# Mixture-of-experts language-model layer: the down-projection of each expert with activations stationary and weights moving, and its bias loaded spread over the partitions

## The chip, the cores and the metric

The kernel runs on 1 core of one Trainium2 chip. The metric is the device time of one execution in microseconds, and lower is better. Three runs of the kernel before gave 678.63, 682.59 and 689.67 us; the median is 682.59 us.

## The reference

The input is 2 x 2048 token ids, so 4096 tokens of 256 features. An embedding in two factors is followed by one attention block and then by a mixture of 48 experts in which each expert chooses its own 128 tokens. Only the last part is touched by the change:

```
logits = xf @ Wr.T
vals, idx = jax.lax.top_k(logits.T, cap)          # 48 experts, cap = 128 tokens each
w = jax.nn.softmax(vals, axis=-1)
xg = xf[idx]
h = gelu(jnp.einsum('ecd,esdm->ecsm', xg, W1) + b1[:, None])
y = jnp.einsum('ecsm,esmk->ecsk', h, W2) + b2[:, None]
y = y.reshape(E, cap, D) * w[..., None]
out = jnp.zeros_like(xf).at[idx.reshape(-1)].add(y.reshape(-1, D))
```

An expert has 4 sub-blocks (s). In each, a token's 256 features go to 256 hidden values (W1), through a GELU, and then to 64 of the 256 outputs (W2). Everything is float32, and both biases are non-zero.

## The kernel before, in words

The program has four stages: embedding and attention, the output projection with the router logits, the choice of tokens by VectorE, and the expert stage. The change is in the expert stage, which walks over 48 experts. Each engine has its own hand-written order and they meet at semaphores.

TensorE, for expert e (`expert`, line 844): `tokens_transpose(e + 1)` turns the 128 x 256 gathered tokens of the next expert (2 transposes, L797); `up(e, half 0)` and `up(e, half 1)` do the up-projection (L807), each 8 matmuls with a 128 x 128 piece of W1 stationary and 128 tokens moving; between the two halves stand `turn(e - 2)` (L828) and either `spread_rows` (L835, even e) or `fold` (L841, odd e); at the end comes `down(e - 1)` (L820). `down` has 8 matmuls with a 128 x 64 piece of W2 stationary and the activations of 128 tokens moving. So its result has features on the partitions; v = 0 and 1 write partitions 0 to 63 and 64 to 127. The trace shows every float32 matmul that is not a transpose as two weight loads and two matmuls (x16 for 8).

ScalarE does the GELUs (L1053), which also add b1. VectorE, at its step e, reads the result of `down(e - 2)` with b2 added per partition (`yT_copy`, L1319, two of 128 x 128), copies the turned tokens of e + 1 (L1312), and scales the result that TensorE has turned back with the routing weight (`y_out`, L1327). For an odd expert it then adds what `fold` left in PSUM (L1332): the contribution of the even expert to rows that both experts hold. `later_rows` and `same_rows` (L1336 to L1346) find those rows.

GpSimd issues, with indirect DMAs, the gather of each expert's tokens (`fetch`, L564) and the addition of each result to the output in DRAM (`add_out`, L578), four y buffers deep. A pair of additions is issued only when both additions of the pair before it have landed (`e_out`).

SyncE loads the weights: 12 slots, each 1 MB of W1 (L333) and 256 KB of W2 (L334) for one expert. The first 12 are loaded while VectorE chooses the tokens, and expert 0 waits for all of them (`e_w_first`). Afterwards slot s is loaded again once `down` of its expert is done (`e_yT`), 12 experts ahead.

Of the kernel before, what the change touches and what calls it, by code (L numbers as in the profile page):

```python
# [30 lines left out]
P = 128  # L31
# [4 lines left out]
ALU = mybir.AluOpType  # L36
# [13 lines left out]
def tower_kernel(nc, ids, A, B, WqT, WkT, WvT, WoT, bqkv, bo, WrT, W1, b1T, W2, b2T, out):  # L50
    RANK, E = B.shape
    NX, _, EW = W1.shape
    T = ids.shape[0] * ids.shape[1]
# [3 lines left out]
    NH2 = E // P  # L57
# [4 lines left out]
    SUB = 4  # L62
    MID = EW // (NH2 * SUB)
    MH = MID // P
    KO = E // SUB
# [3 lines left out]
    G = CH // 8  # L69
# [7 lines left out]
    with ctx:  # L77
        def sb(name, shape, dt=F32):
            return ctx.enter_context(nc.sbuf_tensor(name, shape, dt))

        def sem(name):
            return ctx.enter_context(nc.semaphore(name))


        big = sb("big", [P, 4 * P * G])
# [5 lines left out]
        WN = EW + SUB * MH * KO  # L91
        WS = 12
        w_slot = [big[:, s * WN:(s + 1) * WN] for s in range(WS)]
        y_t = sb("y_t", [P, NH2, NB, H, P])
        work = sb("work", [P, 5760])
        ident = sb("ident", [P, P])
# [29 lines left out]
        prob_xn = sb("prob_xn", [P, 8 * E])  # L126
# [14 lines left out]
        res_sb, h2_sb, xn2 = (v.rearrange("p (k n e) -> p k n e", k=2, n=2) for v in (res_sb, h2_sb, xn2))  # L141
        xn2T = prob_xn[:, 4 * E:8 * E].rearrange("p (k h t) -> p k h t", k=2, h=NH2)
        bo_sb, _ = carve(b_sb, 0, E)
        logits, at = carve(work, at, S)
        LP = 64 + NX
        att0, at = carve(work, at, 2 * E)
# [14 lines left out]
        b2_sb, at = carve(y_flat, at, NX * NH2)  # L161
# [34 lines left out]
        yT_sb, at = carve(work, at, E)  # L196
# [72 lines left out]
        t_lg = sem("t_lg")  # L269
        t_lg_sb = sem("t_lg_sb")  # L270
        s_b1 = sem("s_b1")
        s_b2 = sem("s_b2")

        c_pad = sem("c_pad")
        c_cand = sem("c_cand")
# [27 lines left out]
        e_h = sem("e_h")  # L303
        e_act = sem("e_act")
        e_yT = sem("e_yT")
        e_yT_sb = sem("e_yT_sb")
        e_y = sem("e_y")
        e_y_sb = sem("e_y_sb")
        e_out = sem("e_out")
        s_spare = sem("s_spare")  # L310
# [20 lines left out]
        def load_weights(eng, e, slot, done):  # L331

            eng.dma_start(slot[:, 0:EW], W1[bass.ds(e, 1), :, :].rearrange("a p n -> (a p) n")).then_inc(done, 16)  # L333
            eng.dma_start(slot[:, EW:WN], W2[bass.ds(e, 1), :, :].rearrange("a p n -> (a p) n")).then_inc(done, 16)  # L334

        def is_last(c):
            return isinstance(c, int) and c == NC + 1
# [18 lines left out]
        def _(sp):  # L356
# [88 lines left out]

            sp.wait_ge(t_att, NT // 2)
            sp.dma_start(b1_sb[:, :], b1T).then_inc(s_b1, 16)
            sp.dma_start(b2_sb[:, :], b2T).then_inc(s_b2, 16)

            with sp.Fori(0, WS) as s:  # L450
                load_weights(sp, s, big[:, bass.ds(s * WN, WN)], e_w_first)

            with sp.Fori(0, NX // WS - 1) as i:
                for s in range(WS):
                    e = i * WS + s
                    new = sp.snap(e + WS)
                    sp.wait_ge(e_yT, e + 1)
                    load_weights(sp, new, w_slot[s], e_w[s])
            sp.wait_ge(e_out, 16 * NX)


# [128 lines left out]
        def _(pe):  # L590
# [220 lines left out]
            def down(e, k, s):  # L811

                w2 = w_slot[s][:, EW:WN].rearrange("p (s m k) -> p s m k", s=SUB, m=MH)
                pe.wait_ge(e_act, 2 * e + 2)
                wait_from_first(pe, e_y_sb, e - 1)
                for h in range(NH2):
                    for mh in range(MH):
                        for v in range(2):
                            ss = 2 * h + v
                            last = pe.matmul(bank[2 + k][KO * v:KO * v + KO, h * P:(h + 1) * P], w2[:, ss, mh, :],  # L820
                                             act[:, k, MH * ss + mh, :], start=(mh == 0), stop=(mh == MH - 1))
                last.then_inc(e_yT, 1)

            def turn(e, k):

                pe.wait_ge(e_yT_sb, 2 * e + 2)
                for h in range(NH2):
                    last = pe.transpose(bank[2 + k][:, E + h * P:E + (h + 1) * P], yT_sb[:, h * P:(h + 1) * P], ident[:, :])  # L828
                last.then_inc(e_y, 1)

            def spread_rows(e, pair):

# [11 lines left out]
            def expert(e, s, w_use, more=True):  # L844


                first = isinstance(e, int)
                if more:
                    tokens_transpose(e + 1, (s + 1) % 2, (s + 1) % 4)
                pe.wait_ge(e_xgT_sb, e + 1)  # L850
                if isinstance(w_use, int) and w_use == 0:
                    pe.wait_ge(e_w_first, 32 * WS)
                else:
                    pe.wait_ge(e_w[s], 32 * w_use)
                up(e, s % 2, s, 0)
                if not (first and e < 2):
                    turn(e - 2, s % 2)
                if s % 2 == 0:
                    spread_rows(e, (WS // 2) * w_use + s // 2)
                elif not (first and e < 3):  # L860
                    fold(e - 3, (s - 3) % WS, (WS // 2) * w_use + (s - 1) // 2 + 1)
                up(e, s % 2, s, 1)
                if not (first and e < 1):
                    down(e - 1, (s + 1) % 2, (s - 1) % WS)
# [9 lines left out]
            turn(NX - 2, 0)  # L874
            down(NX - 1, 1, WS - 1)
            turn(NX - 1, 1)
            fold(NX - 2, WS - 2, NX // 2)


# [185 lines left out]
        def _(dve):  # L1065
# [248 lines left out]
            def yT_copy(e, k):  # L1314

                dve.wait_ge(e_yT, e + 1)
                wait_from_first(dve, e_y, e)
                for h in range(NH2):
                    dve.tensor_scalar(yT_sb[:, h * P:(h + 1) * P], bank[2 + k][:, h * P:(h + 1) * P],  # L1319
                                      b2_sb[:, bass.ds(NH2 * e + h, 1)], None, ALU.add).then_inc(e_yT_sb, 1)  # L1320

            def y_out(e, k, s, pair):

                dve.wait_ge(e_y, e + 1)
# [24 lines left out]
            dve.wait_ge(s_b2, 16)  # L1349
            xgT_copy(0, 0)  # L1350
            for e in range(8):
                if e >= 2:
                    yT_copy(e - 2, e % 2)
                xgT_copy(e + 1, (e + 1) % 2)
                if e % 2 == 0:
                    later_rows(e)
                if e >= 2:
                    y_out(e - 2, e % 2, (e + 2) % 4, (e - 2) // 2)
                if e % 2 == 0:
                    same_rows(e, e // 2, e // 2 % 2)  # L1360
            with dve.Fori(2, NX // 4 - 1) as i:
                for s in range(4):
                    e = 4 * i + s
                    yT_copy(e - 2, s % 2)
# [3 lines left out]
                    y_out(e - 2, s % 2, (s + 2) % 4, 2 * i + s // 2 - 1)  # L1368
                    if s % 2 == 0:
                        same_rows(e, 2 * i + s // 2, s // 2)  # L1370
            for e in range(NX - 4, NX + 2):
                yT_copy(e - 2, e % 2)
# [4 lines left out]
                y_out(e - 2, e % 2, (e + 2) % 4, (e - 2) // 2)  # L1377
                if e < NX and e % 2 == 0:
                    same_rows(e, e // 2, e // 2 % 2)

# [35 lines left out]
```

## Time and profile before

| | |
|---|---|
| median of 3 runs | 682.59 us (678.63 to 689.67) |
| the profiled execution's own time | 679.63 us |
| its span, first to last instruction | 677.8 us |
| mean granted TensorE clock | 0.938 |
| busy: PE, PEld, DVE, ACT, POOL | 561.6, 448.9, 320.4, 277.1, 245.6 us |
| expert stage: first L807 at, last POOL issue at | 400.0 us, 669.5 us |

PE is TensorE's matmul row and PEld its weight-load row, which overlaps PE. A matmul's duration holds its way through the array, so neighbours overlap in time, and what one costs in a stream is the distance between starts, or a group's share of the chain of waits divided by its count. Clock 1.00 in a window stands for 2.4 GHz and 0.50 for 1.2 GHz.

### The profile page before, as it was taken

What the parts mean: (1) busy time and instruction counts of PE and PEld (TensorE: products, weight loads), DVE (VectorE), ACT (ScalarE), POOL (GpSimd) and SP (SyncE); (2) the same over time, 40 slices, a digit from 0 to 9 for tenths busy, and PEclk for the clock granted to TensorE, in tenths of its full rate; (3) what the DMA queues carried; (4) which work ended last, traced back from release to release, by engine and by line L of the source; (5) the groups of instructions that cost most, each with busy time, mean ns of one, the idle gap of its engine ahead of it and who ended that gap; (6) DMA issues with size and microseconds to landing.
All of it is one profiled execution on the core that took longest, in us unless ns stands there. A gap on an engine that the chain in (4) does not pass through costs nothing.

```text
span 677.8 us, 15334 instructions
## 1 busy us (share of the span) xinstructions
PE 561.6 (83%) x5348; PEld 448.9 (66%) x5348; DVE 320.4 (47%) x853; ACT 277.1 (41%) x643; POOL 245.6 (36%) x242
## 2 busy tenths in 40 slices
PE   1388699998899988899920069999999999999993
PEld 0133576566567656766610059999999999999992
DVE  4542435537263530577799933333343333334332
ACT  2133446565554644354420014444444444444441
POOL 7555023445212111433400033443535354436522
PEclk9888899999999989999975559999999999999998
DMA  3137513564626344357689715999998999894322
GB/s 105 23 105 203 141 56 103 148 130 108 173 62 170 93 125 112 101 182 233 220 282 418 291 47 183 282 284 286 273 296 279 285 294 292 273 288 74 55 29 24
DMA packets 97389, 120.77 MB, mean 178 GB/s; under 512 B 58688, under 2 KB 79040, under 8 KB 91200
## 3 DMA queue, kind: packets, MB, share of 16 engines
q1 hardware_dynamic: 81920, 90.25, 41.3%
q0 software_dynamic: 15424, 29.90, 18.6%
q8 instruction: 31, 0.51, 0.3%
q14 instruction: 14, 0.11, 0.1%
HBM read 88.66 MB, written 31.46 MB: 177 GB/s over the span
## 4 chain that ended last, share of the span: by engine, by line
PE 64%; DVE 9%; DMA 7%; issue 6%; SPq 6%; ACT 4%; POOL 3%; POOLq 0%; DVEq 0%; ACTq 0%
PE att_ps L807 25%; PE bank L820 7%; PE att_ps L642 7%; PE bank L624 5%; PE bank L680 5%; DVE y_t L1229 3%; PE att_ps L662 3%; DMA big<-qkv_dram 3%; DMA qkv_dram<-work 3%; PE bank L797 3%; SPq L384 3%; SPq L378 2%; POOL rows_sb L475 2%; PE att_ps L744 2%; PE bank L828 1%
## 5 line engine op out<-in xcount | busy, mean ns | idle before, releaser
L807 PE MATMUL att_ps<-work,big 128*128 128x128 f32 x1536 | 189.4, 277 | 0.0
L807 PEld LDWEIGHTS att_ps<-work,big 128*128 128x128 f32 x1536 | 183.3, 194 | 1.4 <-issue 0.2
L1053 ACT ACTIVATE work<-att_ps,y_t 128x128 f32<-128x128 f32 x384 | 109.8, 369 | 150.1 <-PE att_ps L807 150.1
L578 POOL DMA_INDIRECT out<-work,y_t x48 | 76.0, 1583 | 133.6 <-DMA out<-work,y_t 70.2
L624 PE MATMUL bank<-work 128*128 128x512 f32 x192 | 93.2, 612 | 0.5 <-ACT work L898 0.5
L491 POOL DMA_DIRECT2D qkv_dram<-work x48 | 27.4, 571 | 158.7 <-ACT work L911 103.4
L564 POOL DMA_INDIRECT work<-xn_dram,y_t x48 | 47.6, 991 | 73.6 <-DVE y_t L1290 55.2
L1319 DVE TENSOR_SCALAR work<-bank,y_t 128x128 f32<-128x128 f32 x96 | 29.3, 347 | 92.5 <-PE bank L820 90.2
L662 PE MATMUL att_ps<-big,prob_t 128*32 128x64 f32 x1024 | 55.6, 398 | 5.4 <-ACT prob_t L930 5.4
L662 PEld LDWEIGHTS att_ps<-big,prob_t 128*32 128x32 f32 x1024 | 48.8, 149 | 15.7 <-issue 7.8
L624 PEld LDWEIGHTS bank<-work 128*128 128x128 f32 x192 | 34.8, 197 | 32.0 <-issue 30.4
L642 PE MATMUL att_ps<-big 128*32 128x64 f32 x1024 | 46.4, 370 | 10.2 <-DMA big<-qkv_dram 10.2
L642 PEld LDWEIGHTS att_ps<-big 128*32 128x32 f32 x1024 | 43.8, 177 | 16.1 <-issue 10.7
L1327 DVE TENSOR_SCALAR work<-bank,y_t 128x256 f32<-128x256 f32 x48 | 23.2, 484 | 62.6 <-PE bank L828 58.9
L820 PE MATMUL bank<-work,big 128*64 128x128 f32 x768 | 52.5, 279 | 0.0
L820 PEld LDWEIGHTS bank<-work,big 128*64 128x64 f32 x768 | 40.9, 136 | 5.8 <-issue 0.2
L1077 DVE BATCH_NORM_STATS2 bn<-work 128x6 f32<-128x256 f32 x64 | 24.3, 422 | 40.1 <-ACT work L889 39.5
L911 ACT ACTIVATE work<-bank,bqkv_sb 128x512 f32<-128x512 f32 x32 | 31.1, 973 | 29.6 <-PE bank L624 24.4
L475 POOL DMA_INDIRECT rows_sb<-A,ids_sb x32 | 37.9, 1183 | 10.6 <-issue 9.3
L523 POOL TENSOR_TENSOR work<-work,b_sb 128x512 f32<-128x512 f32 x16 | 22.6, 1417 | 42.1 <-DMA out<-work 27.6
L1090 DVE TENSOR_SCALAR work<-work,mean_var,rstd 128x256 f32<-128x256 f32 x64 | 33.9, 576 | 1.2
L1128 DVE COPY prob_xn<-att_ps 128x512 f32<-128x512 f32 x16 | 11.9, 743 | 40.1 <-PE att_ps L662 40.0
(143 smaller groups left out, 681.1 us busy)
## 6 DMA issues: line engine op xcount, KB each, us to landing
big<-W SPq DMA_DIRECT2D x48, 1024.0 KB, 5.9
qkv_dram<-work POOLq DMA_DIRECT2D x48, 256.0 KB, 2.8
big<-qkv_dram SPq DMA_DIRECT2D x192, 64.0 KB, 2.7
big<-W SPq DMA_DIRECT2D x48, 256.0 KB, 8.0
work<-h_dram SPq DMA_DIRECT2D x16, 256.0 KB, 3.0
out<-work SPq DMA_DIRECT2D x16, 256.0 KB, 3.0
xn_dram<-work SPq DMA_DIRECT2D x16, 256.0 KB, 2.2
h_dram<-work POOLq DMA_DIRECT2D x28, 128.0 KB
```

The costliest lines, as they stand in the source:

```text
L475: pool.indirect_dma_start(out=rows_sb[:, k, :], out_offset=None, in_=A, in_offset=bass.IndirectOffsetOnAxis(ap=ids_sb[:, t:t + 1], axis=0) ...
L564: pool.indirect_dma_start(out=xg[:, e % 4, :], out_offset=None, in_=xn_dram, in_offset=bass.IndirectOffsetOnAxis(ap=tok_idx[:, e:e + 1], a ...
L578: pool.indirect_dma_start(out=out, out_offset=bass.IndirectOffsetOnAxis(ap=rows, axis=0), in_=y_sb[:, e % 4, :], in_offset=None, compute_o ...
L624: last = pe.matmul(bank[2 + n % 2][:, :], wqkv_sb[:, n // 2, h, f:f + P], xnT[:, cp, h, :], start=(h == 0), stop=(h == NH2 - 1))
L642: last = pe.matmul(att_ps[32 * q:32 * q + 32, 2 * cp + half, at:at + 4 * H], q_op[:, :, g], k_bd[cp][:, :, g], start=True, stop=True)
L662: last = pe.matmul(att_ps[32 * q:32 * q + 32, 2 * cp + half, at:at + 4 * D], prob_t[:, half, be, 2 * q + a, :, :].rearrange("p b h -> p (b ...
L680: last = pe.matmul(bank[2 + k][:, n * E:(n + 1) * E], att_sb[k][:, h, n, :], wo_sb[:, h, :], start=(h == 0), stop=(h == NH2 - 1))
L807: last = pe.matmul(h_bank[2 * k + half][:, q * P:(q + 1) * P], w1[:, h, ss, mh * P:(mh + 1) * P], xgT[:, k, h * P:(h + 1) * P], start=(h = ...
L820: last = pe.matmul(bank[2 + k][KO * v:KO * v + KO, h * P:(h + 1) * P], w2[:, ss, mh, :], act[:, k, MH * ss + mh, :], start=(mh == 0), stop ...
L911: sc.activation(to, of, ACT.Identity, bias=bqkv_sb[:, n:n + 1]).then_inc(s_qkv_sb, 1)
L1053: last = sc.activation(act[:, k, n, :], h_bank[2 * k + half][:, q * P:(q + 1) * P], ACT.Gelu, bias=b1_sb[:, bass.ds(e * SUB * MH + n, 1)])
L1090: last = dve.tensor_scalar(dst[:, n, :], src[:, n, :], mean_var[:, k, n, 0:1], rstd[:, n:n + 1], ALU.subtract, ALU.mult)
```

## The change

`down` now has the activations stationary (128 x 128) and a 128 x 64 piece of W2 moving. The result has the tokens on the partitions and all 256 features in a row. `turn` is gone, and so are `yT_copy` and the buffer between. The bias b2 can no longer be a value per partition, so it is loaded for each expert as its 256 values repeated on all 128 partitions (128 KB), in 12 slots of its own. VectorE adds it, then scales (even expert) or scales and adds the fold in one instruction (odd expert). SyncE issues the bias load behind the weight loads of the same expert and waits for `e_y_b`. VectorE's loop has 12 experts in its body instead of 4, since each slot has its own address.

```
+        b2_in_big = (4 * P * G - WS * WN) // E
+        b2_slot = [big[:, WS * WN + s * E:WS * WN + (s + 1) * E] if s < b2_in_big else
+                   prob_xn[:, (s - b2_in_big) * E:(s - b2_in_big + 1) * E] for s in range(WS)]
...
-            sp.dma_start(b2_sb[:, :], b2T).then_inc(s_b2, 16)
...
+            eng.dma_start(b2_slot[s], b2[bass.ds(e, 1), :].to_broadcast([P, E])).then_inc(done, 16)
...
+            for s in range(WS):
+                load_bias(sp, s, s, e_w_first)
...
                     sp.wait_ge(e_yT, e + 1)
                     load_weights(sp, new, w_slot[s], e_w[s])
+                    sp.wait_ge(e_y_b, e + 1)
+                    load_bias(sp, new, s, e_w[s])
...
-                for h in range(NH2):
+                for ss in range(SUB):
                     for mh in range(MH):
-                        for v in range(2):
-                            ss = 2 * h + v
-                            last = pe.matmul(bank[2 + k][KO * v:KO * v + KO, h * P:(h + 1) * P], w2[:, ss, mh, :],
-                                             act[:, k, MH * ss + mh, :], start=(mh == 0), stop=(mh == MH - 1))
+                        last = pe.matmul(bank[2 + k][:, KO * ss:KO * ss + KO], act[:, k, MH * ss + mh, :], w2[:, ss, mh, :],
+                                         start=(mh == 0), stop=(mh == MH - 1))
                 last.then_inc(e_yT, 1)
-
-            def turn(e, k):
-
-                pe.wait_ge(e_yT_sb, 2 * e + 2)
-                for h in range(NH2):
-                    last = pe.transpose(bank[2 + k][:, E + h * P:E + (h + 1) * P], yT_sb[:, h * P:(h + 1) * P], ident[:, :])
-                last.then_inc(e_y, 1)
...
-                    pe.wait_ge(e_w_first, 32 * WS)
+                    pe.wait_ge(e_w_first, 48 * WS)
                 else:
-                    pe.wait_ge(e_w[s], 32 * w_use)
+                    pe.wait_ge(e_w[s], 48 * w_use)
                 up(e, s % 2, s, 0)
-                if not (first and e < 2):
-                    turn(e - 2, s % 2)
...
-                dve.tensor_scalar(y_sb[:, s, :], bank[2 + k][:, E:2 * E], sel_w[:, bass.ds(e, 1)], None,
-                                  ALU.mult).then_inc(e_y_sb if k == 0 else e_y_w, 1)
-                if k == 1:
+                dve.tensor_tensor(y_sb[:, s, :], bank[2 + k][:, 0:E], bias, ALU.add).then_inc(e_y_b, 1)
+                dve.wait_ge(e_y_b, e + 1)
+                if k == 0:
+                    dve.tensor_scalar(y_sb[:, s, :], y_sb[:, s, :], sel_w[:, bass.ds(e, 1)], None, ALU.mult
+                                      ).then_inc(e_y_sb, 1)
+                else:
                     dve.wait_ge(e_fold, pair + 1)
-                    dve.wait_ge(e_y_w, pair + 1)
-                    dve.tensor_tensor(y_sb[:, s, :], bank[1][:, E:2 * E], y_sb[:, s, :], ALU.add).then_inc(e_y_sb, 1)
+                    dve.scalar_tensor_tensor(y_sb[:, s, :], y_sb[:, s, :], sel_w[:, bass.ds(e, 1)], bank[1][:, E:2 * E],
+                                             ALU.mult, ALU.add).then_inc(e_y_sb, 1)
```

On TensorE, in the program order of the expert stage, two experts of the kernel before read as follows (an even one, then an odd one; 64x128 is stationary columns 64, moving columns 128; xN counts matmuls, not their two passes):

```order
L797 MATMUL bank0<-ident,work 128x128 x2
L807 MATMUL att_ps<-work,big 128x128 x8
L828 MATMUL bank2<-ident,work 128x128 x2
L835 MATMUL bank1<-work,y_t 128x128
L807 MATMUL att_ps<-work,big 128x128 x8
L820 MATMUL bank3<-work,big 64x128 x8
L797 MATMUL bank0<-ident,work 128x128 x2
L807 MATMUL att_ps<-work,big 128x128 x8
L828 MATMUL bank3<-ident,work 128x128 x2
L841 MATMUL bank1<-work 128x256
L807 MATMUL att_ps<-work,big 128x128 x8
L820 MATMUL bank2<-work,big 64x128 x8
```

The same two experts on TensorE in the changed kernel (L804 is the transpose of the tokens, L814 the up-projection, L833 and L839 `spread_rows` and `fold`, L825 `down`):

```order
L804 MATMUL bank0<-ident,work 128x128 x2
L814 MATMUL att_ps<-work,big 128x128 x8
L833 MATMUL bank1<-work,y_t 128x128
L814 MATMUL att_ps<-work,big 128x128 x8
L825 MATMUL bank3<-big,work 128x64 x8
L804 MATMUL bank0<-ident,work 128x128 x2
L814 MATMUL att_ps<-work,big 128x128 x8
L839 MATMUL bank1<-work 128x256
L814 MATMUL att_ps<-work,big 128x128 x8
L825 MATMUL bank2<-big,work 128x64 x8
```

The two transposes between the halves of the up-projection are gone, `down` keeps its place and its count, and its columns have changed places. On SyncE, the loads of one expert in the loop of the changed kernel:

```order
L333 ISA [waits e_yT]
L333 DMA big<-W 128x2048
L334 ISA
L334 DMA big<-W 128x512
L338 ISA [waits e_y_b]
L338 DMA prob_xn<-b 128x256
```

The third load and its wait are new, and the weight loads of the next expert stand behind that wait.

## Rows read from the trace of the kernel before

**Rows 1.** The page, 40 slices of the span: TensorE and DMA busy.

```profile
PE   1388699998899988899920069999999999999993
...
DMA  3137513564626344357689715999998999894322
```

**Rows 2.** Windows, 440 to 600 us: busy (x count) per engine, clock, DMA share, GB/s.

```profile
440.00:600.00 160.00, 160.00 (x1569) 150.77 (x1568) 61.27 (x188) 66.32 (x232) 70.59 (x55) 1.00 0.93 284
```

**Rows 3.** Chain of waits, one expert from 551 us: start us, us on the chain, what.

```profile
551.32 0.22 PE bank L828 x2
551.53 0.43 PE bank L841 x2
551.97 1.78 PE att_ps L807 x16
553.75 1.02 PE bank L820 x16
554.78 0.37 PE bank L797 x2
555.14 1.79 PE att_ps L807 x16
```

**Rows 4.** Single lines: duration ns min/median/max, first and last start us, forms.

```profile
L820 PEld LDWEIGHTS bank<-work,big x768: 132/137/137, 410.4 to 666.6; 128*64 128x64 f32 x192
...
L807 PEld LDWEIGHTS att_ps<-work,big x1536: 186/192/337, 400.0 to 663.4; 128*128 128x128 f32 x192
L807 PE MATMUL att_ps<-work,big x1536: 272/275/421, 400.2 to 663.5; 128*128 128x128 f32 x192
...
L841 PE MATMUL bank<-work x48: 379/380/382, 419.1 to 668.2; 128*128 128x256 f32 x48
```

**Rows 5.** Timeline of TensorE at clock 0.50: start us, us, engine, line, shapes.

```profile
392.68 0.55 PEld L783 LDWEIGHTS att_ps<-y_t 128*128 128x128 f32 x2
392.76 0.63 PE L783 MATMUL att_ps<-y_t 128*128 128x48 f32 x2
...
393.11 0.55 PEld L784 LDWEIGHTS att_ps<-y_t 128*128 128x128 f32 x2
...
400.00 3.54 PEld L807 LDWEIGHTS att_ps<-work,big 128*128 128x128 f32 x16
...
403.42 0.55 PEld L835 LDWEIGHTS bank<-work,y_t 128*128 128x128 f32 x2
```

**Rows 6.** Windows around the start of the expert stage, columns as in rows 2.

```profile
380.00:385.00 5.00, 0.00 (x0) 0.00 (x0) 5.00 (x5) 0.00 (x0) 0.00 (x0) 0.50 0.94 379
385.00:390.00 5.00, 0.00 (x0) 0.00 (x0) 3.72 (x7) 0.00 (x0) 0.00 (x0) 0.50 0.03 11
...
395.00:405.00 10.00, 6.56 (x29) 6.06 (x30) 3.55 (x14) 1.30 (x2) 5.83 (x6) 0.50 0.27 79
```

**Rows 7.** Timeline of POOL, first additions of two neighbouring pairs: start, us, [idle before].

```profile
574.62 1.59 POOL L578 DMA_INDIRECT out<-work,y_t  x1 [5.20 <-DMA out<-work,y_t]
577.82 1.59 POOL L578 DMA_INDIRECT out<-work,y_t  x1 [0.30 <-issue]
587.48 1.59 POOL L578 DMA_INDIRECT out<-work,y_t  x1 [6.78 <-DMA out<-work,y_t]
```

**Rows 8.** Waits, 400 us to the end: total us, times, longest us.

```profile
DVE work L1327 <- DMA out<-work,y_t: 3.7, 3, 1.3
```

**Rows 9.** Timeline of the last two experts: start us, us, engine, line.

```profile
663.74 1.09 PE L820 MATMUL bank<-work,big 128*64 128x128 f32 x16
...
667.06 0.61 DVE L1319 TENSOR_SCALAR work<-bank,y_t 128x128 f32<-128x128 f32 x2 [0.55 <-PE bank L820]
667.57 1.55 POOL L578 DMA_INDIRECT out<-work,y_t  x1 [3.09 <-DMA out<-work,y_t]
...
668.79 0.42 DVE L1332 TENSOR_TENSOR work<-bank,work 128x256 f32<-128x256 f32 x1
669.49 1.55 POOL L578 DMA_INDIRECT out<-work,y_t  x1 [0.38 <-DVE work L1332]
```

More of the change, by code:

```diff
@@ L47, in wait_from_first, with tower_kernel @@
     eng.wait_ge(sem, count)
-def tower_kernel(nc, ids, A, B, WqT, WkT, WvT, WoT, bqkv, bo, WrT, W1, b1T, W2, b2T, out):
+def tower_kernel(nc, ids, A, B, WqT, WkT, WvT, WoT, bqkv, bo, WrT, W1, b1T, W2, b2, out):
     RANK, E = B.shape
@@ L143, in tower_kernel @@
         bo_sb, _ = carve(b_sb, 0, E)
+        b2_slot = [big[:, WS * WN + s * E:WS * WN + (s + 1) * E] if s < b2_in_big else
+                   prob_xn[:, (s - b2_in_big) * E:(s - b2_in_big + 1) * E] for s in range(WS)]
+        assert WS - b2_in_big <= 4
         logits, at = carve(work, at, S)
@@ L160, in tower_kernel @@
         topiT, at = carve(y_flat, at, P)
-        b2_sb, at = carve(y_flat, at, NX * NH2)
         b1_sb, at = carve(y_flat, at, NX * SUB * MH)
@@ L195, in tower_kernel @@
         act = act.rearrange("p (k s t) -> p k s t", k=2, t=P)
-        yT_sb, at = carve(work, at, E)
         y_sb, at = carve(work, at, 4 * E)
@@ L271, in tower_kernel @@
         s_b1 = sem("s_b1")
-        s_b2 = sem("s_b2")
         c_pad = sem("c_pad")
@@ L305, in tower_kernel @@
         e_yT = sem("e_yT")
-        e_yT_sb = sem("e_yT_sb")
-        e_y = sem("e_y")
+        e_y_b = sem("e_y_b")
         e_y_sb = sem("e_y_sb")
@@ L334, in load_weights, with load_bias @@
             eng.dma_start(slot[:, EW:WN], W2[bass.ds(e, 1), :, :].rearrange("a p n -> (a p) n")).then_inc(done, 16)
+        def load_bias(eng, e, s, done):
+            eng.dma_start(b2_slot[s], b2[bass.ds(e, 1), :].to_broadcast([P, E])).then_inc(done, 16)
         def is_last(c):
@@ L873, in _ @@
                 expert(NX - WS + s, s, NX // WS - 1, more=s < WS - 1)
-            turn(NX - 2, 0)
             down(NX - 1, 1, WS - 1)
-            turn(NX - 1, 1)
             fold(NX - 2, WS - 2, NX // 2)
@@ L1312, in xgT_copy, with y_out @@
                 dve.tensor_copy(xgT[:, k, :], bank[0][:, 0:E]).then_inc(e_xgT_sb, 1)
-            def yT_copy(e, k):
+            def y_out(e, k, s, pair, bias):
                 dve.wait_ge(e_yT, e + 1)
[L1317 to L1324, printed above, removed]
                 if not (isinstance(e, int) and e < 4):
                     dve.wait_ge(e_out, 16 * 2 * (pair - 1))
-                dve.tensor_scalar(y_sb[:, s, :], bank[2 + k][:, E:2 * E], sel_w[:, bass.ds(e, 1)], None,
-                                  ALU.mult).then_inc(e_y_sb if k == 0 else e_y_w, 1)
-                if k == 1:
+                dve.tensor_tensor(y_sb[:, s, :], bank[2 + k][:, 0:E], bias, ALU.add).then_inc(e_y_b, 1)
[4 more added lines that the diff above has]
+                else:
                     dve.wait_ge(e_fold, pair + 1)
-                    dve.wait_ge(e_y_w, pair + 1)
-                    dve.tensor_tensor(y_sb[:, s, :], bank[1][:, E:2 * E], y_sb[:, s, :], ALU.add).then_inc(e_y_sb, 1)
+                    dve.scalar_tensor_tensor(y_sb[:, s, :], y_sb[:, s, :], sel_w[:, bass.ds(e, 1)], bank[1][:, E:2 * E],
+                                             ALU.mult, ALU.add).then_inc(e_y_sb, 1)
             def later_rows(e):
@@ L1347, in same_rows @@
                                          tok_f[:, bass.ds(e, 1)], ALU.mult, ALU.add).then_inc(e_red, 1)
-            dve.wait_ge(s_b2, 16)
             xgT_copy(0, 0)
-            for e in range(8):
-                if e >= 2:
-                    yT_copy(e - 2, e % 2)
+            for e in range(WS):
                 xgT_copy(e + 1, (e + 1) % 2)
@@ L1357, in _ @@
                 if e >= 2:
-                    y_out(e - 2, e % 2, (e + 2) % 4, (e - 2) // 2)
+                    y_out(e - 2, e % 2, (e + 2) % 4, (e - 2) // 2, b2_slot[e - 2])
                 if e % 2 == 0:
                     same_rows(e, e // 2, e // 2 % 2)
[L1361 to L1364, printed above, removed]
+            with dve.Fori(1, NX // WS - 1) as i:
+                for s in range(WS):
+                    e = WS * i + s
                     xgT_copy(e + 1, (s + 1) % 2)
@@ L1367, in _ @@
                         later_rows(e)
-                    y_out(e - 2, s % 2, (s + 2) % 4, 2 * i + s // 2 - 1)
+                    y_out(e - 2, s % 2, (s + 2) % 4, (WS // 2) * i + s // 2 - 1, b2_slot[(s - 2) % WS])
                     if s % 2 == 0:
-                        same_rows(e, 2 * i + s // 2, s // 2)
-            for e in range(NX - 4, NX + 2):
-                yT_copy(e - 2, e % 2)
+                        same_rows(e, (WS // 2) * i + s // 2, s // 2 % 2)
+            for e in range(NX - WS, NX + 2):
                 if e + 1 < NX:
@@ L1376, in _ @@
                     later_rows(e)
-                y_out(e - 2, e % 2, (e + 2) % 4, (e - 2) // 2)
+                y_out(e - 2, e % 2, (e + 2) % 4, (e - 2) // 2, b2_slot[(e - 2) % WS])
                 if e < NX and e % 2 == 0:
@@ L1407 @@
         "W2": c(W2.reshape(NX, SUB, MID // P_, P_, K).transpose(0, 3, 1, 2, 4)).reshape(NX, P_, -1),
-        "b2T": c(np.asarray(L0_ffn_b2).reshape(-1, P_).T),
+        "b2": c(np.asarray(L0_ffn_b2).reshape(NX, -1)),
     }
```

## Prediction

> **What bounds the kernel now.** I read the slices of the page first: TensorE is at 9 tenths from slice 25 to the end, and the DMA engines are at 9 tenths for most of the same stretch [rows 1]. Either could be the bound, so the windows come next: from 440 to 600 us TensorE is busy 160.00 of 160 us at clock 1.00 (2.4 GHz), VectorE 61 us, and the DMA share is 0.93 [rows 2]. The chain of waits decides: in the expert stage it is made of TensorE groups alone, end to end [rows 3]. One expert there is 1.79 (up, half 0) + 0.22 (turn) + 0.22 or 0.43 (spread or fold) + 1.78 (up, half 1) + 1.02 (down) + 0.37 (tokens) = 5.4 or 5.6 us, 5.5 in the mean, 11.0 for a pair. So what TensorE pays or saves per expert counts in full, 48 times, and VectorE's work is worth nothing as long as it stays in time.
>
> **The transposes that go.** `turn` has 0.22 us on the chain per expert [rows 3]. Gain 0.22.
>
> **The turned down-projection.** It keeps its 8 matmuls, 16 passes in the trace. What changes is what a pass loads and what it streams. From the durations: 64 columns of weights take 137 ns and 128 take 192, so 0.86 ns a column, 55 ns for 64 and 110 for 128. A moving operand of 128 columns takes 275 ns and one of 256 takes 380, so 0.82 ns a column, 53 ns for 64 and 105 for 128 [rows 4].
> - Before: load 64 (55 ns), stream 128 (105 ns), and a pass costs 1.02/16 = 64 ns on the chain [rows 3], less than its stream: passes that write the two halves of the partitions overlap.
> - After: load 128 (110 ns), stream 64 (53 ns). No two passes can overlap in the array now, since each fills all 128 columns. The question is whether a pass costs the load or the stream. The trace has such a shape, 128 stationary with 48 moving, at clock 0.50: two passes start 0.43 us after the two before them, 215 ns a pass. At the same clock the up-projection, 128 with 128 moving, has 16 passes from 400.00 to 403.42, 214 ns a pass [rows 5]. Nearly three times the stream, and the same price: the load paces both. At clock 1.00 the up-projection's pass is 1.79/16 = 112 ns [rows 3], so I take 112 ns: down = 16 x 0.112 = 1.79 us against 1.02, cost 0.77.
> - Bounds: from below two half-clock loads, 215/2 = 107 ns, 1.72 us, cost 0.70. If the stream paced it, 16 x 0.053 = 0.85 us, a gain of 0.17; if load and stream added up, 16 x (0.110 + 0.053) = 2.61 us, cost 1.59. I take the rows with the shape nearest to the new one, which exclude both of these at clock 0.50; neither is shown at clock 1.00, so both are rivals below.
>
> The Trainium skill ("TensorE: Matmul & The Clock Gate", section "LDWEIGHTS (loading the stationary operand)") puts a weight load at its columns divided by 1.2, whatever the rows: 107 ns for 128. That speaks against this change, and with it the sum would be the low end, 16 x 0.107 = 1.71 us. The trace agrees within 3 ns (110). The same page (Part 3, "What overlaps and what doesn't") says that a load overlaps matmuls in flight only when their row groups differ. In both kernels all passes use all rows, so by that rule load and stream would add up. The trace disagrees for the up-projection: 110 + 105 would be 215 ns, and a pass is 112 at clock 1.00.
>
> **Per expert**: 0.77 - 0.22 = +0.55 us; with the low end 0.70 - 0.22 = +0.48.
>
> **How often.** `turn` and `down` of experts 0 to 45 stand before or inside the steady chain: 46 x 0.55 = 25.3 us (22.1 with the low end). The last two experts end in another chain [rows 9]: from the start of `down(46)` at 663.74 to the last POOL issue at 669.49 are 5.75 us. In it POOL's addition of expert 46 waits until 667.57 for the landing of the pair before, and issues for 1.55, so the addition of 47 can't be issued before about 669.4 on that scale, however early its data is. On TensorE two downs of 1.79 end at +3.58, the fold of 46 adds 0.6, and one VectorE instruction of about 0.5 and POOL's 0.28 follow: ready at +5.0. So the last issue stays at about +5.7, and the tail costs and gives nothing.
>
> **VectorE.** Per pair there go four L1319 (0.61 for two), two L1327 of 0.48 and one L1332 of 0.42, and there come two additions of PSUM and SBUF (0.42 each, as L1332), one scaling from SBUF and one scale-and-add, between 0.3 and 0.6 each [rows 9]. About 2.6 us a pair become 1.8: less, and off the chain. The add no longer waits for `turn`; it is done some 1.5 us after `down`. Cost and gain 0.
>
> **The bias loads.** First the twelve before expert 0. The DMA engines are at 0.94 until 385 and at 0.03 after that, and the first L807 starts at 400.0 [rows 5, 6]: 15 us are idle. A load of 128 KB in 128 rows of 1 KB has the shape of a gather; six of these between 395 and 405 take 0.27 x 10 = 2.7 us of all engines, 0.45 each [rows 6]. Twelve cost 5.4 us, at twice the price 11, and both fit. Cost 0; if the cover were gone, 5.4. Then one per expert: the engines are busy 0.93 x 5.5 = 5.1 us per expert, with the bias 5.6, and an expert now lasts 5.5 + 0.55 = 6.05: the share stays at 0.92. So the slower TensorE makes room for the added bytes. SyncE's new wait for `e_y_b` holds the weight loads of the next expert behind it, but these are released by the next `e_yT`, 6 us after the last, and the wait ends about 1.5 us after it. Loads run 12 experts ahead, 66 us. Cost 0.
>
> **Sum.** 679.6 + 25.3 = 704.9 us, against the profiled execution's own time (span 677.8 and 1.8 around it); 701.7 with the low end. The profiled one lies 3.0 us below the median of the three runs, so a median could also come out at 708. I forecast 705.
>
> **Rivals.**
> 1. *The stream sets the pace* (faster). With 64 moving columns a pass would cost 53 ns at full clock: -0.17 - 0.22 = -0.39 us per expert, 46 times, -17.9: 662 us. For it: half the columns stream through. Against: the 48-column passes at 215 ns [rows 5].
> 2. *The weight loader runs further ahead.* If loads and streams were only bound by their own sums over an expert, the loader would need (32 + 16 + 2 + 2) x 0.107 = 5.6 us against 5.5 now: +0.1 x 46, some 684 us. Against: in steps of one kind the chain always shows the price of a single pass, and the down-projection streams only half of what it loads, with nothing left over from the up-projection, whose loads are as long as its streams [rows 4].
> 3. *The chain of additions into DRAM takes over* (slower still). A pair of additions starts only after the pair before has landed. First additions at 574.62 and 587.48 are 12.9 us apart [rows 7], over TensorE's 11.0 of a pair; POOL is behind there and VectorE already waited for it 3.7 us in total [rows 8]. TensorE's pair grows to 12.1, which gives the chain room. But if the bias packets lengthen each landing by 1 us, pairs of 13 us run against 12.1 for the 18 pairs under weight loads: 0.9 x 18 = 16, less the one pair of slack in the y buffers (about 6): +10, 715 us. It decides from a landing of more than 12.1 - 4.8 = 7.3 us (4.8 is from the first issue of a pair to the end of the second, 574.62 to 579.41).
> 4. *Load and stream add up*: 1.59 - 0.22 = 1.37 per expert, +63: 743 us. This is what the second rule above would make of it; the up-projection's passes speak against it.
>
> **Chances.** Forecast 0.80, rival 1 0.04, rival 2 0.05, rival 3 0.09, rival 4 0.02. The range: the forecast's own is 700 to 709 (low end, and the median of three instead of the profiled one); downward I open it half-way to rival 2, to 694, and upward to rival 3 with 1 us to spare, 716. A measurement of this kernel tells about 2% from no change, 13.7 us. Faster is rival 1 alone, 0.04. Within 2% are rival 2 and a small part of the forecast (if the runs before come out high, as 689.67 did): 0.11. Slower: 0.85.
>
> **What would show it.** In the profile after: `down` 16 passes in 1.7 to 1.8 us on the chain, at clock 1.00; no line with two transposes between the halves; TensorE still busy all through the stage, one expert in 6.0 us; the loads' busy share up; DMA share 0.9 and the first L814 at 400 as before; VectorE's L1313 not waiting for DMA for more than a few us. It is wrong if a down pass is far from 112 ns, if TensorE shows idle time in the stage (rival 3, or weights late), or if the first L814 comes later than 400.

## The result and the profile after

The changed kernel takes 693.32 us (median of 10 runs, 690.76 to 699.74), the kernel before 679.49 us (median of 10, 675.37 to 689.67). The ratio is 1.022 with a 95% interval of 1.018 to 1.026, with the interval on both sides of 2%. The medians lie 13.8 us apart and the ratio stands for 15, since here and below it leaves out runs that are over 1.5% above the fastest of their kernel, such as the 689.67. The profiled execution took 692.22 us with a span of 690.3, against 679.63 and 677.8 before.

The windows of the changed kernel, with the columns of [rows 2] (busy and count per engine, clock, DMA share, GB/s):

```profile
385.00:390.00 5.00, 0.97 (x4) 0.62 (x4) 2.55 (x9) 0.00 (x0) 0.00 (x0) 0.50 0.24 76
...
440.00:600.00 160.00, 160.00 (x1422) 159.28 (x1421) 46.86 (x138) 62.71 (x220) 69.60 (x54) 1.00 0.96 290
```

TensorE is still busy all of the time at clock 1.00, but it gets through 1422 passes in the 160 us instead of 1569, and its weight-load row went from 150.8 to 159.3 of 160 us: the loader is full. VectorE fell from 61 to 47 us, which is worth nothing while TensorE is never idle. The DMA share went from 0.93 to 0.96.

The chain of waits of the changed kernel over two experts (L804 turns the tokens, L814 is up, L833 spread, L839 fold, L825 down):

```profile
549.56 0.23 PE bank L804 x2
549.78 1.79 PE att_ps L814 x16
551.57 0.22 PE bank L833 x2
551.79 1.79 PE att_ps L814 x16
553.58 1.73 PE bank L825 x16
555.31 0.23 PE bank L804 x2
555.54 1.79 PE att_ps L814 x16
557.32 0.43 PE bank L839 x2
557.76 1.78 PE att_ps L814 x16
559.54 1.73 PE bank L825 x16
561.27 0.23 PE bank L804 x2
```

Against [rows 3]: down 1.02 to 1.73, turn 0.22 to nothing, and the tokens' transposes 0.37 to 0.23. The pair takes 561.27 - 549.56 = 11.71 us against 11.0, so +0.35 us per expert, and 46 x 0.35 = 16.1.

The stage as a whole, from the first up-projection to the last POOL issue: 400.2 to 669.5 is 269.3 us before, 398.0 to 682.1 is 284.0 after, +14.8. Of the 16.1 some 1.2 was given back at the start, where the clock still rises: from the first pass of up to the first down are 410.4 - 400.2 = 10.2 us before and 407.0 - 398.0 = 9.0 after, with the same passes in it (the second half of the first up-projection took 2.40 us on the chain before and 1.79 after). That the stage began 2.2 us earlier lies in stages that the change doesn't touch; over all profiles here it began between 395.9 and 404.2, so I compare stage lengths where I compare single executions.

Single lines of the changed kernel (duration ns min/median/max), for [rows 4]:

```profile
L825 PEld LDWEIGHTS bank<-big,work x768: 192/192/192, 406.9 to 679.8; 128*128 128x128 f32 x192
L825 PE MATMUL bank<-big,work x768: 222/275/275, 407.0 to 679.8; 128*128 128x64 f32 x192
```

The load is the 128-column load that [rows 4] has for the up-projection, 192 ns. The matmul with 64 moving columns has the modelled duration of one with 128: that number tells nothing here, and the distance between starts does.

The waits of the changed kernel from 400 us on (total us, times, longest), for [rows 8]:

```profile
POOL out L585 <- DMA out<-work,y_t: 55.9, 15, 5.2
...
DVE work L1313 <- DMA out<-work,y_t: 2.6, 1, 2.6
```

and of the kernel before:

```profile
POOL out L578 <- DMA out<-work,y_t: 70.2, 14, 7.2
...
PEld bank L797 <- issue: 7.7, 45, 0.2
```

TensorE has no row of its own in the first view, so it waited for nothing, and POOL's additions wait less for landings than before (55.9 against 70.2 us). A landing is, here and below, the time from the end of an addition's issue on POOL to the start of the addition that waits for it. The last line is about the kernel before: its weight loader stood still 45 times, 0.17 us each, ahead of the tokens' transposes. The changed kernel has no such row. The tail of the changed kernel, for [rows 9]:

```profile
676.41 3.68 PE L825 MATMUL bank<-big,work 128*128 128x64 f32 x32
...
680.20 1.55 POOL L585 DMA_INDIRECT out<-work,y_t  x1 [3.01 <-DMA out<-work,y_t]
...
682.06 1.55 POOL L585 DMA_INDIRECT out<-work,y_t  x1 [0.30 <-issue]
```

From the start of the last two downs to the last issue are 5.65 us (5.75 before), with the landing of the pair before still in between.

### The profile page after: what moved, and what is told of

It reads as the page before. It is cut to its first block, busy times and chain, and to the rows that moved or that the text cites. A ratio compares the mean times of both kernels' runs of the same rounds, so it can differ in the third digit from the quotient of the medians.

```text
span 690.3 us, 14998 instructions
## 1 busy us (share of the span) xinstructions
PE 575.7 (83%) x5252; PEld 477.5 (69%) x5252; DVE 297.2 (43%) x781; ACT 275.4 (40%) x643; POOL 243.5 (35%) x242
## 4 chain that ended last, share of the span: by engine, by line
PE 67%; DVE 11%; DMA 6%; issue 5%; SPq 4%; POOL 3%; ACT 2%; POOLq 0%; DVEq 0%; ACTq 0%
PE att_ps L814 25%; PE bank L825 12%; PE bank L631 6%; PE att_ps L649 6%; PE bank L687 4%; PE att_ps L669 3%; DVE y_t L1223 3%; DMA qkv_dram<-work 3%; PE att_ps L751 2%; PE bank L804 2%; PE bank L613 1%; PE bank L839 1%; SPq L382 1%; SPq L388 1%; DMA big<-qkv_dram 1%
## 5 line engine op out<-in xcount | busy, mean ns | idle before, releaser
L814 PE MATMUL att_ps<-work,big 128*128 128x128 f32 x1536 | 188.5, 276 | 0.0
L814 PEld LDWEIGHTS att_ps<-work,big 128*128 128x128 f32 x1536 | 182.4, 193 | 1.2
L825 PE MATMUL bank<-big,work 128*128 128x64 f32 x768 | 90.9, 272 | 0.0
L825 PEld LDWEIGHTS bank<-big,work 128*128 128x128 f32 x768 | 89.5, 192 | 0.0
L1306 DVE COPY work<-bank 128x256 f32<-128x256 f32 x48 | 20.4, 425 | 138.0 <-PE bank L804 138.0
L482 POOL DMA_INDIRECT rows_sb<-A,ids_sb x32 | 36.0, 1125 | 10.7 <-issue 9.3
L1122 DVE COPY prob_xn<-att_ps 128x512 f32<-128x512 f32 x16 | 13.5, 843 | 42.1 <-PE att_ps L669 42.0
L1320 DVE SCALAR_TENSOR_TENSOR work<-work,y_t,bank 128x256 f32<-128x256 f32 x24 | 11.5, 480 | 36.0 <-PE bank L839 35.9
```

Of the source, the lines that this page charges most:

```text
L482: pool.indirect_dma_start(out=rows_sb[:, k, :], out_offset=None, in_=A, in_offset=bass.IndirectOffsetOnAxis(ap=ids_sb[:, t:t + 1], axis=0) ...
L814: last = pe.matmul(h_bank[2 * k + half][:, q * P:(q + 1) * P], w1[:, h, ss, mh * P:(mh + 1) * P], xgT[:, k, h * P:(h + 1) * P], start=(h = ...
L825: last = pe.matmul(bank[2 + k][:, KO * ss:KO * ss + KO], act[:, k, MH * ss + mh, :], w2[:, ss, mh, :], start=(mh == 0), stop=(mh == MH - 1))
```

## The experiments

My theory after the result: TensorE is the bound in both kernels, a pass costs its weight load once that is as long as its stream or longer, the bias loads and VectorE's order are free, and the gap that vanished ahead of the tokens' transposes belonged to the 64-column passes. Rivals: the bias loads or the additions into DRAM carry part of the +15 us; the stream sets the price; the gap belongs to the transposes' own waits.

**1. Twice the moving columns.** In the changed kernel, the W2 operand is 128 columns wide:

```
-  last = pe.matmul(bank[2 + k][:, KO * ss:KO * ss + KO], act[:, k, MH * ss + mh, :], w2[:, ss, mh, :], ...)
+  last = pe.matmul(bank[2 + k][:, P * (ss // 2):P * (ss // 2) + P], act[:, k, MH * ss + mh, :],
+                   w2f[:, P * ss:P * ss + P], ...)
```

> The changed kernel with twice the moving columns in down: 128 instead of 64 columns of the W2 slot per matmul, so that the products are partly of the wrong sub-block. Load theory: a pass stays at its load, 108 to 112 ns, down 1.73 to 1.79 us, the time within 3 us of the changed kernel. Stream theory (streaming is the price and loads hide): down doubles or at least grows by half a microsecond, 25 us or more slower.

One run: 692.79 us. The chain of waits of this kernel (L826 is down):

```profile
547.44 1.79 PE bank L826 x16
549.23 0.22 PE bank L804 x2
```

Doubling the stream costs 1.79 - 1.73 = 0.06 us per expert (1.73 is the changed kernel's), 4 ns a pass. The stream theory (rival 1 of the prediction) is out at full clock too, and so is the sum of load and stream (rival 4): 64 more streamed columns would have added 52 ns to each pass.

**2. Half the stationary columns.** In the changed kernel, `act[:, k, MH * ss + mh, 0:64]` into `bank[2 + k][0:64, ...]`, still 64 moving.

> The changed kernel with half the stationary columns in down: only tokens 0 to 63 of each expert are computed (64 stationary, 64 moving), the other half of the result is whatever the bank held. Load theory: a pass falls from 108 ns to about the load of 64 columns, 55 to 64 ns, down 0.88 to 1.02 us, the time 33 us or so under the changed kernel if the gap ahead of the tokens' transposes stays small, 27 if the gap of 0.15 us comes back (it should, if it goes with 64-column passes). Stream theory: no change, since the moving columns are the same 64.

One run: 687.82 us, so the expected time failed by over 20 us, while the pass did what was expected. The chain of waits while TensorE was still the bound:

```profile
443.79 1.07 PE bank L825 x16
444.86 0.37 PE bank L804 x2
445.23 1.79 PE att_ps L814 x16
```

and the same view a hundred microseconds later:

```profile
539.36 7.85 DMA out<-work,y_t
...
551.36 8.81 DMA out<-work,y_t
```

Half the stationary columns bring the pass from 108 to 1.07/16 = 67 ns with the same stream, so the load sets the price of a pass that loads 128 columns. The 0.37 us for the transposes came back with the 64-column loads. But a TensorE that needs less than before met another bound: the landings of the additions into DRAM (the 7.85 and 8.81 us hold 1.6 us of issuing each). Between 440 and 600 us TensorE is busy 151.0 of 160 us, and its clock, which is 1.00 there in the changed kernel, is 0.96 in the mean, so the idle time costs a little more than itself.

**3. The old operands in the changed kernel.** `down` as before, no turn, with the bias loads and VectorE's new order.

> The changed kernel with the down-projection's operands as before (64 columns of W2 stationary, 128 tokens moving, features on the partitions) and still without the transposes back, so each expert's result is added in untransposed order. Load theory (TensorE is the bound and a pass of down costs its weight load; the bias loads are free): down falls from 1.73 to 1.02 us and the tokens' transposes rise from 0.23 to 0.37, so an expert takes 5.86 - 0.57 = 5.29 us and the time is some 27 us under the changed kernel and 10 to 11 us under the kernel before (669). Rival (part of the extra time is from the bias loads or from VectorE's new order, not from down): the time stays above 675.

Measured: 682.62 us, ratio to before 1.004 (1.000 to 1.007). The chain of waits early in the stage (L827 is down):

```profile
426.10 1.02 PE bank L827 x16
427.12 0.37 PE bank L804 x2
```

Down was 1.02 and the transposes 0.37 again, 5.2 us for an expert with spread and 5.4 with fold, but the time is 13 us over the expected 669. The windows of this kernel:

```profile
440.00:600.00 160.00, 152.30 (x1476) 142.95 (x1474) 48.34 (x141) 64.99 (x228) 71.70 (x56) 0.99 0.97 302
```

and its waits from 400 us on (total us, times, longest):

```profile
POOL out L585 <- DMA out<-work,y_t: 98.1, 19, 7.1
...
DVE work L1315 <- DMA out<-work,y_t: 13.0, 11, 3.0
...
PE bank L804 <- DMA work<-xn_dram,y_t: 9.0, 5, 2.4
```

TensorE now idles 7.7 of 160 us and waits for gathered tokens, which POOL can't issue while it waits for a landing. The first additions of twelve pairs run from 464.80 to 594.42 us, 11.8 us a pair, where TensorE would need 10.6. Of the 11.8, 4.8 are POOL's issuing and 7.0 the landing, as between these two pairs:

```profile
584.44 1.59 POOL L585 DMA_INDIRECT out<-work,y_t  x1 [0.31 <-issue]
...
594.42 1.59 POOL L585 DMA_INDIRECT out<-work,y_t  x1 [7.09 <-DMA out<-work,y_t]
```

The rival of this experiment had named the bias loads and VectorE. It was neither by itself, since the next two kernels have both and reach the expected time. Whether they have a part in the chain of additions is the question of experiment 6.

**4. Two ways to relieve the chain of additions.** (a) POOL issues both gathers of a pair first, then both additions:

```
-            for e in range(NX + ahead):
-                if e < NX:
-                    fetch(e)
-                if e >= ahead:
-                    add_out(e - ahead)
+            for e in range(0, NX + ahead, 2):
+                for j in range(2):
+                    if e < NX:
+                        fetch(e + j)
+                for j in range(2):
+                    if e >= ahead:
+                        add_out(e + j - ahead)
```

> old_down_in_after (old operands in down, no transposes back) with POOL's order changed: both gathers of a pair are issued first and then both additions, so that a pair of additions costs POOL 1.59 + 0.30 + 1.59 = 3.5 us between landing and landing instead of 4.8. Chain theory (below about 11.9 us per pair the chain of additions into DRAM is the bound, not TensorE): 1.3 us less per pair while the weights load, 16 to 18 pairs, so up to 20 us faster than old_down_in_after (682.6), and at best 13, as TensorE's own 10.6 per pair takes over: 669 to 674. Rival (something else took the 13 us that were missing, such as the bias loads or VectorE's order): no change.

(b) Only half of W1 is loaded in the loop: `sp.dma_start(w_slot[s][:, 0:EW // 2], W1[..., 0:EW // 2])`.

> old_down_in_after with only the first half of W1's columns loaded for experts 12 to 47 (the other half keeps another expert's weights), so 0.5 MB less of 1.4 MB for the DMA engines per expert. Chain theory, with its cause in the shared DMA engines: landings of the additions fall from 6 to 7 us to 3 or 4 as in the unloaded part of the stage, the chain drops out, TensorE is busy throughout at 5.29 us per expert, and the time is 667 to 671. If the landings are long for a reason of their own (the additions themselves), the time stays at 680 or more.

Measured: (a) 673.36 us (ratio 0.987, 0.983 to 0.991), (b) 669.03 us (0.984, 0.980 to 0.988). Both inside what the chain theory expected. Windows of (a), then of (b):

```profile
440.00:600.00 160.00, 160.00 (x1580) 150.35 (x1579) 51.06 (x149) 69.23 (x243) 73.45 (x57) 1.00 1.01 320
```

```profile
440.00:600.00 160.00, 160.00 (x1573) 150.47 (x1573) 51.24 (x152) 68.41 (x240) 77.33 (x60) 1.00 0.86 223
```

TensorE is busy throughout in both. In (b) the timeline of POOL shows what the weight loads do to a landing:

```profile
500.46 1.59 POOL L588 DMA_INDIRECT out<-work,y_t  x1 [1.91 <-DMA out<-work,y_t]
506.25 1.59 POOL L588 DMA_INDIRECT out<-work,y_t  x1 [2.91 <-DVE work L1325]
510.96 1.59 POOL L588 DMA_INDIRECT out<-work,y_t  x1 [1.82 <-DMA out<-work,y_t]
```

The addition issued from 506.25 to 507.84 had landed by 510.96, in 3.1 us. In experiment 3 the second addition of a pair landed 4.5 to 8.4 us after its issue, 7.0 in the mean. Its pairs issue the two additions further apart than experiment 3 does, but that isn't the cause: in the kernel before, two additions issued from 612.00 and 615.20 us, after the last weight load (issued at 604.99), landed 3.2 us after the second. So the long landings come from sharing the DMA engines with the weights, and with them the chain of additions is a second bound right beside the first. It was so in the kernel before: the first additions of fifteen pairs between 450.50 and 612.00 us ran at 11.5 us a pair against TensorE's 11.0; the y buffers took that up, and POOL caught up once the loads had ended.

**5. No turn in the kernel before.** VectorE scales the untransposed result.

> The kernel before without the transposes back: VectorE scales and adds the untransposed result of the down-projection (without its bias; the bias is added into a buffer nobody reads). Load theory: 0.22 us less per expert on TensorE and nothing else, 46 to 48 times, 10 to 11 us faster than before (669). Rival (the turn is hidden, or its removal brings a new wait for the additions into DRAM): less than 4 us.

Measured: 675.75 us, ratio 0.991 (0.985 to 0.997), so 6 us instead of 10 to 11. Like experiment 3 it leaves the result untransposed. The chain of waits of this kernel shows the landings in it (`DMA out<-work,y_t` 64.0% of 545 to 557 us), and TensorE was busy 157.3 of 160 us between 440 and 600. The turn is on the path, but a part of what it gives back is lost to the chain of additions. Between this kernel and experiment 3 lie 7 us in the medians and 8.7 in the stage of the profiled executions (261.2 against 269.9), with the same work on TensorE; the latter has the bias loads and VectorE's new order.

**6. Which of the two it is.** Experiment 3 without the bias loads of the loop:

> old_down_in_after (682.6 us, bound by the chain of additions into DRAM under the weight loads) without the bias loads of the loop, so the first twelve biases serve all experts. If the bias loads lengthen the chain once it is the bound, the time falls to that of no_turn, which has the same work on TensorE and no bias loads: 674 to 677, with TensorE idle less than the 7.7 us of 160 between 440 and 600 us. If they don't matter and the difference between the two is VectorE's order, it stays at 681 or more.

The runs were 664.15, 674.16, 677.65 and one of 833.90 us at a clock of 0.65; their scatter doesn't settle it. Three of the four lie below experiment 3, as the bias loads would have it, but no interval supports that. The windows of the profiled execution (677.65 us):

```profile
440.00:600.00 160.00, 156.52 (x1527) 146.96 (x1525) 50.31 (x147) 67.27 (x236) 69.37 (x55) 0.99 0.93 286
600.00:660.00 60.00, 56.71 (x539) 53.41 (x538) 17.50 (x52) 23.05 (x81) 28.68 (x22) 0.97 0.39 74
```

TensorE idles 3.5 of 160 us instead of 7.7, but then 3.3 of 60 instead of 1.3. The stage takes 268.1 us against 269.9, and where POOL waits for a landing under weight loads that is still 7 us in the mean. So in this execution taking the bias loads away gave back 1.8 of the 8.7 us. It stays open whether the rest is VectorE's order or scatter.

**7. No bias loads in the loop of the changed kernel.**

```
-                    sp.wait_ge(e_y_b, e + 1)
-                    load_bias(sp, new, s, e_w[s])
```

> The changed kernel without the bias loads of the loop and without the wait ahead of them: the first twelve biases serve all experts, so the bias added is that of another expert from expert 12 on. Load theory: the same time as the changed kernel within 0.5% (693), TensorE 5.86 us per expert, with a DMA share some 0.08 lower between 440 and 600 us. Rival (the bias loads slow the weights or the additions into DRAM): 3 us or more faster.

Measured: 692.46 us (ratio to before 1.019, 1.013 to 1.025, against 1.022 for the changed kernel), stage 283.9 us against 284.0. DMA share 0.91 against 0.96: a bias load takes 0.05 x 5.86 = 0.29 us of the engines, not the 0.45 that I had estimated. Where TensorE is the bound, the bias loads are free. (From expert 12 on this kernel adds the bias of another expert.)

**8. The halves one after the other.** The loop over v outermost in the kernel before's `down`.

> The kernel before with the loop over v outermost in the down-projection, so that four pairs of passes write partitions 0 to 63 and then four write 64 to 127, instead of alternating pass pair by pass pair. Overlap theory (a pass costs 64 ns because neighbours write different halves): down rises from 1.02 to 16 x 0.105 = 1.7 us, about +0.7 us per expert, some 710 us. Rival (a pass of 64 stationary columns costs its load, 55 to 64 ns, whatever the order): no change. On the gap ahead of the tokens' transposes (0.37 us on the chain before, 0.23 in the changed kernel): if it belongs to the change from 64-column to 128-column passes it stays at 0.37; if it comes from instructions supplied too slowly behind passes of 64 ns it goes to 0.23.

One run: 705.86 us. The chain of waits of this kernel:

```profile
551.21 1.51 PE bank L820 x16
552.72 0.37 PE bank L797 x2
553.09 1.79 PE att_ps L807 x16
```

A pass costs 94 ns instead of 64, so alternating between the halves of the partitions is worth 30 ns a pass, 0.49 us per expert. The direction was the expected one; the price was not the full stream of 105 ns, and why it is 94 stays open. The gap stays at 0.37 behind passes of 94 ns, so a supply of instructions that is too slow behind passes of 64 ns is not its cause.

**9. The tokens' transposes between the halves of up**, first in the kernel before, then in the changed one. VectorE's `later_rows` goes ahead of its copy:

```
                 up(e, s % 2, s, 0)
...
+                if more:
+                    tokens_transpose(e + 1, (s + 1) % 2, (s + 1) % 4)
```

> The kernel before with the transposes of the next tokens moved from the start of an expert to behind the turn between the halves of the up-projection, so that the up-projection follows the down-projection directly (VectorE's diag instruction goes ahead of its copy of the tokens so that nothing waits in a circle). If the 0.15 us gap belongs to the waits or the shape of the tokens' transposes, it goes away: 5.36 us per expert, some 7 us (1%) faster, 672. If it belongs to whatever follows the 64-column passes (their shape or their pace), it moves to the first up-projection pass, and the time stays within 0.5% of before.

> The changed kernel with the tokens' transposes moved between the halves of the up-projection. Here the 0.15 us gap is absent (0.23 us on the chain for the two), so nothing is to be gained: the same time as the changed kernel within 0.5%. If moving them gains as much here as in the kernel before, the gap was misread and the gain comes from the order itself.

Measured: 682.17 us (1.004, 1.001 to 1.008) in the kernel before, 697.10 us in the changed one (1.026, 1.015 to 1.036, against 1.022). The chain of the first:

```profile
550.01 1.02 PE bank L820 x16
551.03 1.98 PE att_ps L807 x16
553.01 0.22 PE bank L828 x2
553.23 0.22 PE bank L797 x2
```

and of the second:

```profile
548.83 1.73 PE bank L825 x16
550.57 1.84 PE att_ps L814 x16
```

The transposes now cost 0.22 in both. The up-projection behind `down` costs 1.98 in the first and 1.84 in the second, where it was 1.79 in the old order: 0.05 goes with the new order, which fits both kernels being a little slower than in the old order (the second by 0.5%, just over what was expected, though the intervals overlap), and 1.98 - 1.84 = 0.14 goes with the 64-column passes, the same as 0.37 - 0.23. The idle time of the weight loader moved along: in the first kernel it stands ahead of L807, 46 times 0.17 us. So the gap moved to whatever loads 128 columns behind 64-column passes. It is in every kernel with such passes whose chain I read (before, experiments 2, 3, 8 and the first here), and in none where down loads 128.

**10. POOL's order in the kernel before.** The order of experiment 4a, both gathers and then both additions, with nothing else changed.

> The kernel before with the same order on POOL (both gathers, then both additions). TensorE is the bound there at 11.0 us per pair and never waits for POOL, so the time stays within 0.5% of before; the idle time of POOL ahead of its additions moves from the landing of the pair before to VectorE's result. If it is over 1% faster, the chain was already on the critical path before and my reading of the first profile missed it.

Measured: 677.83 us, ratio 0.997 (0.994 to 1.000). TensorE stays at 160.00 of 160 us. That is 2 us less by the ratio, with an interval from 0 to 4: the chain of additions costs the kernel before little or nothing. No version here that computes the full result clearly beats the kernel before.

## Why the prediction was right in its direction and too high in its size

- **The bound and the path.** Right: TensorE's groups alone made the chain before and after, it was never idle, and VectorE's saving of 14 us in 160 was worth nothing.
- **A down pass costs the load.** Right, and shown by experiments 1 and 2: 108 ns with 128 loaded and 64 streamed, 112 with 128 and 128, 67 with 64 and 64. The value taken for the sum, 112 ns, was the up-projection's, where load and stream are equally long; the bound from below (107) was the better one. The term "cost 0.77" measured 0.71, which is 2.8 us of the miss.
- **The turn.** Its 0.22 us left the chain, as taken.
- **The step that failed.** In "Per expert" the tokens' transposes stood at 0.37 us on both sides. They fell to 0.23, since 0.14 of it was the price of going from 64-column to 128-column passes, which the change does away with (experiments 2, 8 and 9). What the array does in that time stays open. It stood in [rows 3], 0.37 for two transposes against 0.22 for the two of the turn, and in the weight loader's 45 stops ahead of L797, and I didn't ask what made the difference. So the sum per expert was 0.71 - 0.22 - 0.14 = +0.35, not +0.55, and 46 times 0.20 is 9.2 us. The remaining 3.5 us to the 692.2 of the profiled execution are the 1.2 us of the rising clock and the 2.2 us by which the stage began earlier, in neither of which the prediction had a term.
- **The forecast and the range.** 705 was forecast. The median of ten, 693.3, lies 0.7 us below the range's lower end of 694; the measured ratio on the execution that the sum was built on gives 679.6 x 1.022 = 694.5, just inside. That it is inside is luck: the forecast's own mechanism had 700 to 709, and the range reached down to 694 only as half the way to rival 2. The chance of 0.85 for slower by over 2% was too sure for a change that came out at 2.2%.
- **Rival 2.** It is not what happened, though the time came out towards it. It wanted 5.6 us per expert from loads that run ahead, but each step kept the price of its own passes, 1.79 for up and 1.73 for down, and an expert took 5.86.
- **The bias loads, SyncE's wait, the start, the tail.** Right at a cost of 0: experiment 7, the DMA share of 0.24 from 385 to 390 us and the first L814 at 398, and a tail of 5.65 us against 5.7. The DMA share was to stay at 0.92 and was 0.96, since an expert lasts 5.86 us and not 6.05.
- **Rival 3.** It didn't take over in the changed kernel: under the weight loads its landings took 3.6 to 6.5 us where POOL waited for them, so with 4.8 of issuing a pair of additions needed at most 11.3 us against TensorE's 11.7. The 12.9 us of [rows 7] were the longest but one of fourteen distances, 11.5 in the mean. But its mechanism is real: it is the bound as soon as TensorE's pair falls to 10.6 us (experiments 3 to 5).
- **The rules.** The Trainium skill's load time ("TensorE: Matmul & The Clock Gate", "LDWEIGHTS (loading the stationary operand)") gives 107 ns for 128 columns; down measured 108, the trace agrees. For 64 columns that formula of the Trainium skill gives an estimate of 53 ns, and the pass cost 67 with 64 streamed: there the load alone isn't the whole price. The rule of the Trainium skill (same page, Part 3, "What overlaps and what doesn't") that a load overlaps matmuls in flight only with other row groups is contradicted by experiment 1. There the load of 110 ns and the stream of 105 cost 112 together, and the measurement decides.

## What to carry to other kernels

Before turning a matmul round, take the price of a pass from a row that has the new shape's load: 128 columns loaded for 64 streamed cost 108 ns where 64 loaded for 128 streamed, in alternating halves, cost 64. When a group costs more on the chain than its twin elsewhere, ask what stands in front of it: here 0.14 us belonged to the neighbour and went with it. And ask what stands just below the bound: here the turn's 0.22 us per expert, taken away alone, brought 6 us instead of 10, because the chain of additions stood there.

## What the runs showed of the hardware that I had not expected

- Going from passes that load 64 columns to ones that load 128 cost 0.14 us each time (0.37 against 0.23 us, and 1.98 against 1.84 in the other order).
- Passes with 64 loaded columns cost 64 ns when they alternate between the partition halves with 128 streamed, 67 with 64 streamed in one half, and 94 with 128 streamed in one half for eight passes at a time.
- An addition into DRAM of 128 KB landed in about 3.1 us beside half of the W1 loads and in 4.5 to 8.4 us beside all of them (experiment 3), and again in 3.2 us once the loads had ended.
